# A two-axis attention block with a routed expert layer: values in four array quadrants, expert chunks by counts, weights split ahead, and one store of the attention's result

**Profiler page.** How to read it: one execution, slowest core, us unless ns; L and a number is a source line. 1 busy time by engine, 2 the same in 40 slices (tenths; PEclk the granted TensorE clock), 3 DMA queues, 4 the chain that set the end, 5 groups by cost and what they waited for, 6 DMA issues and landing times.

```text
span 5132.4 us, 140622 instructions
## 1 busy us (share of the span) xinstructions
PE 4601.3 (90%) x55208; PEld 4171.8 (81%) x55208; DVE 3398.0 (66%) x6200; ACT 2752.9 (54%) x6763; POOL 2055.5 (40%) x2131
## 2 busy tenths in 40 slices
PE   8999999999866659888888893899999999999997
PEld 7888888888765658778887883788898989898996
DVE  4656555656422237777787783787878787778786
ACT  5766666766522226566565562455454545455453
POOL 2222221222000015566666677344454545444455
PEclk9999999999888879888898896999999999999998
DMA  5555555555477676666665662101111111111000
GB/s 150 159 155 159 154 152 147 161 149 160 137 220 231 179 235 200 185 203 204 200 182 164 198 180 74 45 23 47 36 44 60 33 45 47 61 43 31 11 22 0
DMA packets 748718, 627.04 MB, mean 122 GB/s; under 512 B 380009, under 2 KB 719361, under 8 KB 743793
## 3 DMA queue, kind: packets, MB, share of 16 engines
q1 hardware_dynamic: 575728, 510.83, 33.6%
q0 software_dynamic: 40320, 74.98, 4.6%
q10 hardware_dynamic: 132096, 33.56, 3.4%
HBM read 334.49 MB, written 296.30 MB: 123 GB/s over the span
## 4 chain that ended last, share of the span: by engine, by line
PE 79%; issue 6%; DVE 6%; DMA 4%; POOL 3%; ACTq 1%; ACT 1%; SPq 0%; DVEq 0%; POOLq 0%
PE ps_s L768 17%; PE ps_t L783 16%; PE ps_p L645 9%; PE ps_t L609 9%; PE ps_s L584 5%; PE ps_p L652 4%; PE ps_t L596 4%; PE ps_p L617 3%; PE ps_p L707 3%; PE ps_p L677 3%; DMA v_in<-v_rows 3%; PE ps_s L677 2%; PE ps_t L677 1%; POOL slot_table L1340 1%; PE ps_p L747 1%
## 5 line engine op out<-in xcount | busy, mean ns | idle before, releaser
L783 PE MATMUL ps_t<-w_high,h_high 128*128 128x256 f32 x2560 | 728.0, 284 | 3.6 <-DVE h_low L1233 3.6
L783 PE MATMUL ps_t<-w_low,h_high 128*128 128x256 f32 x2560 | 712.0, 278 | 0.0
L783 PE MATMUL ps_t<-w_high,h_low 128*128 128x256 f32 x2560 | 711.8, 278 | 0.0
L930 ACT ACTIVATE h_raw<-ps_s,b 128x512 f32<-128x512 f32 x640 | 441.7, 690 | 442.1 <-PE ps_s L768 429.3
L1423 POOL DMA_INDIRECT xg<-x_rows,tok_g x336 | 381.0, 1134 | 688.7 <-issue 687.8
L1233 DVE TENSOR_TENSOR h_low<-h_raw,h_high 128x512 fp32r<-128x512 f32 x640 | 431.5, 687 | 320.5 <-ACT h_high L933 320.5
L804 ACT ACTIVATE c_ex<-c_sc,c_max 128x64 f32<-128x64 f32 x2048 | 502.3, 334 | 94.8 <-issue 77.3
L804 ACT ACTIVATE r_ex<-r_sc,r_max 128x64 f32<-128x64 f32 x2048 | 502.7, 334 | 37.0 <-DVE r_max L1005 34.3
L999 DVE TENSOR_TENSOR r_sc<-ps_s,masks 128x1024 f32<-128x1024 f32 x128 | 156.7, 1224 | 514.9 <-PE ps_s L584 514.9
L783 PEld LDWEIGHTS ps_t<-w_high,h_high 128*128 128x128 f32 x2560 | 481.7, 188 | 13.9 <-DVE h_low L1233 6.2
L783 PEld LDWEIGHTS ps_t<-w_low,h_high 128*128 128x128 f32 x2560 | 482.8, 189 | 3.4
(11 more groups left out here) (143 smaller groups left out, 10659.3 us busy)
## 6 DMA issues: line engine op xcount, KB each, us to landing
band<-in_bands SPq DMA_DIRECT2D x64, 768.0 KB, 4.2
v_rows<-v_st SPq DMA_DIRECT2D x256, 132.0 KB, 2.4
v_in<-v_rows SPq DMA_DIRECT2D x128, 264.0 KB
x_in<-in_x SPq DMA_DIRECT2D x128, 256.0 KB, 2.8
xb_rows<-xb_st SPq DMA_DIRECT2D x256, 128.0 KB, 2.7
q_cols<-r_q SPq DMA_DIRECT2D x128, 256.0 KB, 2.4
k_cols<-r_k SPq DMA_DIRECT2D x128, 256.0 KB, 2.3
lepe_rows<-big ACTq DMA_DIRECT2D x64, 512.0 KB, 8.4
```

Source lines behind the costliest of these rows:

```text
L783: last = nc.tensor.matmul(ps_t[:, C * i:C * i + C], x_[:, f, rows], w2_hl[par][w_][:, f, :], start=(k == 0), stop=(k == 3 * FB - 1))
L930: nc.scalar.activation(h_raw[:, f, :], ps_s[:, f % 2, :], ACT.Relu, bias=b1_sb[par][:, f:f + 1]).then_inc(relu_done, 1)
```

**Starting point.**

| | before |
|---|---|
| median of 3 runs | 5143.05 us (5132.69 to 5154.51) |
| profiled execution | 5134.11 us, its span 5132.4 us |
| TensorE busy | 4601.3 us, 90% of the span |
| VectorE busy | 3398.0 us, 66% |
| ScalarE busy | 2752.9 us, 54% |
| GpSimd busy | 2055.5 us, 40% |
| mean granted TensorE clock | 0.936 |
| HBM read, written | 334.49 MB, 296.30 MB |

**Task.**

```python
B, H, W, C = 8, 64, 64, 256          # 8 heads of 32
# attention first along W, then along H, plus a 5x5 depthwise convolution of v
q, k, v = x @ Wq.T + bq, (x @ Wk.T + bk) * scaling, x @ Wv.T + bv
lepe = conv_5x5_depthwise(v, Wlepe) + blepe
attn_w = softmax(einsum('bhqnd,bhknd->bhnqk', qr, kr) + mask_w)
v1 = einsum('bhnqk,bhknd->bhqnd', attn_w, vr)
attn_h = softmax(einsum('bqwnd,bkwnd->bwnqk', qr, kr) + mask_h)
out = einsum('bwnqk,bkwnd->bqwnd', attn_h, v1) + lepe
x = x + out @ Wo.T + bo              # the attention runs on layernorm(x)

# one expert of 8 for each of 32768 tokens, at most 5120 tokens an expert, on layernorm(x)
probs = softmax(t @ gate_w + gate_b)            # t: [32768, 256]
idx, prb = argmax(probs), max(probs)
pos = rank of the token among those of its expert
kept = pos < 5120
hmid = relu(buf @ w1 + b1)                      # w1: 8 x 256 x 1024
ybuf = hmid @ w2 + b2                           # w2: 8 x 1024 x 256
x = x + nan_to_num(ybuf[idx, pos] * prb * kept)
```

**Patch.** The sums of values (the second product of each attention) go to other places: the two lines and the two heads of a pair now use different row and column quarters of the array (head parity sets the column half, line the row half), and the order of output channels, of the stores of the row stage's result and of the loads of the convolution's result follow from it. The normalisation becomes two VectorE operations. The expert stage runs 71 chunks, as many as 32768 tokens in 8 experts can need, and a table made from the counts tells each chunk its slots and weights. The weights are split into halves by VectorE in the row stage, a part of 512 columns in every second step, stored to HBM, and brought in per chunk by an indirect DMA that skips what is there already. The column stage stores its result once, in the output tensor, and the experts gather from there.

```diff
+    USED = TOK // CHUNK + E - 1
+    TABLE = USED + RING
...
-    x2_t = nc.dram_tensor("x2_rows", [TOK, C], F32).ap()
     lg_t = nc.dram_tensor("gate_logits", [TOK, E], F32).ap()
+
+    w1_t = nc.dram_tensor("w1_halves", [E * P, 2 * HALF + FB], F32).ap()
+    w2_t = nc.dram_tensor("w2_halves", [E * P, 2 * HALF + C], F32).ap()
...
-        ps_o = ps_t[:, :].rearrange("p (t n) -> p t n", t=TT)[:, :, 0:VROW].rearrange(
-            "p t (n d) -> p t n d", n=HEADS)
+
+        ps_o = ps_t[:, :].rearrange("p (r t n) -> p t r n", r=2, t=TT)[:, :, :, 0:PARITY * VCOLS].rearrange(
+            "p t r (n d) -> p t r n d", n=PARITY)
...
+            def load_weights(u):
+
+                e, k = u // 8, u % 4
+                if u % 8 < 4:
+                    part = w1[e].rearrange("(c p) n -> p c n", p=P)[:, k // 2, PART * (k % 2):PART * (k % 2) + PART]
+                    sp.dma_start(w_raw[:, :], part).then_inc(w_load, 16)
+                else:
+                    part = w2[e].rearrange("(f p) n -> p f n", p=P)[:, FB // 4 * k:FB // 4 * (k + 1), :]
+                    sp.dma_start(w_raw[:, :].rearrange("p (f n) -> p f n", n=C), part).then_inc(w_load, 16)
+
+            def store_weights(u):
+                e, k = u // 8, u % 4
+                to = (w1_t if u % 8 < 4 else w2_t)[P * e:P * e + P, :]
+                sp.dma_start(to[:, PART * k:PART * k + PART], w_high[:, :].bitcast(F32)).then_inc(w_stored, 16)
+                sp.dma_start(to[:, HALF + PART * k:HALF + PART * k + PART], w_low[:, :].bitcast(F32)
+                             ).then_inc(w_stored, 16)
...
+                if s.valid and s.s % 2 == 1:
+                    sp.wait_ge(w_split, s.turn + 1)
+                    store_weights(s.turn)
+                    if s.turn + 1 < LAST // 2:
+                        load_weights(s.turn + 1)
...
-                    for h2 in range(2):
-                        sp.dma_start(by_column(v1_t, q, h2),
-                                     v1_st[64 * h2:64 * h2 + 64, q.par].rearrange("p t d n -> p t (d n)")
+                    for e in range(2):
+                        sp.dma_start(lines_by_column(v1_t, q)[:, :, PARITY * VCOLS * e:PARITY * VCOLS * (e + 1)],
+                                     v1_st[64 * e:64 * e + 64, q.par].rearrange("p l d n -> p l (d n)")
                                      ).then_inc(v1_stored[q.par], 16)
...
-                    sp.dma_start(lepe_in[:, q.par], token_rows(lepe_t, q)).then_inc(lepe_load[q.par], 16)
+                    for e in range(2):
+                        sp.dma_start(lepe_in[64 * e:64 * e + 64, q.par],
+                                     lepe_t[bass.ds(q.index * ST, ST), P * e:P * e + P].rearrange(
+                                         "(l h) c -> h l c", h=H)).then_inc(lepe_load[q.par], 16)
...
-                        for dram in (x2_t, out_t):
-                            sp.dma_start(tokens_cols(dram, q, s2), x2_st[64 * s2:64 * s2 + 64, q.par]
-                                         ).then_inc(x2_stored[q.par], 16)
+                        sp.dma_start(tokens_cols(out_t, q, s2), x2_st[64 * s2:64 * s2 + 64, q.par]
+                                     ).then_inc(x2_stored[q.par], 16)
...
-                            for e in range(2):
-                                for r in range(2):
-                                    n = 4 * c + 2 * i + e
-                                    rows = slice(64 * r, 64 * r + 64)
+                            for r in range(2):
+                                for e in range(2):
+                                    rows, heads = slice(64 * r, 64 * r + 64), slice(64 * e, 64 * e + 64)
                                     last = nc.tensor.matmul(
-                                        ps_o[rows, t, n, :], exT[rows, 2 * (2 * i + c) + t, 64 * e:64 * e + 64],
-                                        v[rows, t, :, n], start=True, stop=True)
+                                        ps_o[heads, t, r, 2 * c + i, :], exT[rows, 2 * (2 * i + c) + t, heads],
...
+            def chunk(h, par):
+                n = h * 2 + par
+
+                pe.wait_ge(fT_high_done, done(n))
+                pe.wait_ge(w1_load[par], h * 16 + 16)
...
-            def split_weights(e, par):
-                act.wait_ge(w_load, e * 32 + 32)
...
-                link(nc.vector.reciprocal(rec[:, :].rearrange("p (t n) -> p t n", t=TT), ps_o[:, :, :, KEY_DIM]))
-                nc.vector.tensor_tensor(
-                    dst, ps_o[:, :, :, 0:KEY_DIM],
-                    rec[:, :].rearrange("p (t n) -> p t n", t=TT).unsqueeze(3).broadcast_to(
-                        [P, TT, HEADS, KEY_DIM]), ALU.mult).then_inc(o_done, 1)
+                by_line = rec[:, :].rearrange("p (t r n) -> p t r n", t=TT, r=2)
+                link(nc.vector.reciprocal(by_line, ps_o[:, :, :, :, KEY_DIM]))
+                for r in range(2):
+                    last = nc.vector.tensor_tensor(
+                        dst[:, :, r], ps_o[:, :, r, :, 0:KEY_DIM],
+                        by_line[:, :, r].unsqueeze(3).broadcast_to([P, TT, PARITY, KEY_DIM]), ALU.mult)
+                last.then_inc(o_done, 1)
...
+                if s.valid and s.s % 2 == 0:
+                    need(dve, w_load, 16 * s.turn + 16)
+                    need(dve, w_stored, 32 * s.turn)
+                    settle(dve)
+                    link(nc.vector.tensor_copy(w_high[:, :], w_raw[:, :]))
+                    nc.vector.tensor_tensor(w_low[:, :], w_raw[:, :], w_high[:, :].bitcast(F32), ALU.subtract
+                                            ).then_inc(w_split, 1)
...
+            by_chunk = [P, TABLE, E]
+            first = t_base[:, :].unsqueeze(1).broadcast_to(by_chunk)
+            dve.wait_ge(t_made, 6)
+            link(v.tensor_scalar(t_count[:, :], r_run[:, :], float(CAP), None, ALU.min))
+            link(v.tensor_tensor(t_over[:, :, :], t_count[:, :].unsqueeze(2).broadcast_to([P, E, CHUNKS]),
+                                 t_fill[:, :].unsqueeze(1).broadcast_to([P, E, CHUNKS]), ALU.is_gt))
+            link(v.tensor_reduce(t_chunks[:, :], t_over[:, :, :], AX_X, ALU.add))
+            link(v.tensor_tensor_scan(t_base[:, :], ones[:, 0:E], t_chunks[:, :], 0.0, ALU.mult, ALU.add))
+            link(v.tensor_tensor(t_base[:, :], t_base[:, :], t_chunks[:, :], ALU.subtract))
+            link(v.tensor_tensor(t_from[:, :, :], t_n[:, :].unsqueeze(2).broadcast_to(by_chunk), first, ALU.is_ge))
+            link(v.tensor_reduce(t_expert[:, :], t_from[:, :, :], AX_X, ALU.add))
...
+            link(v.memset(t_same[:, 0:2], 0.0))
+            link(v.tensor_tensor(t_same[:, 2:TABLE], t_expert[:, 2:TABLE], t_expert[:, 0:TABLE - 2], ALU.is_equal))
+            link(v.tensor_scalar(t_expert[:, :], t_expert[:, :], float(P), float(-P), ALU.mult, ALU.add))
+            link(v.scalar_tensor_tensor(t_expert[:, :], t_same[:, :], float(NO_TOKEN), t_expert[:, :],
+                                        ALU.mult, ALU.add))
+            link(v.tensor_tensor(t_expert[:, :], t_expert[:, :], t_part[:, :].broadcast_to([P, TABLE]), ALU.add))
+            v.tensor_copy(weights_of[:, :], t_expert[:, :]).then_inc(tables_ready, 1)
...
+            scatter_tokens(0, RT // 4)
+
+            def take_weights(n):
+
+                for dst, src, landed in ((w1x, w1_t, w1_load), (w2x, w2_t, w2_load)):
+                    nc.gpsimd.indirect_dma_start(
+                        out=dst[n % 2][:, :].bitcast(F32), out_offset=None, in_=src,
+                        in_offset=bass.IndirectOffsetOnAxis(ap=weights_of[:, n:n + 1], axis=0),
+                        bounds_check=E * P - 1, oob_is_err=False).then_inc(landed[n % 2], 16)
+
+            def take_slots(n):
+                nc.gpsimd.indirect_dma_start(
+                    out=tok_g[:, n % RING].rearrange("p i c -> p (i c)"), out_offset=None,
+                    in_=slot_t.rearrange("(r i) c -> r (i c)", i=CT),
+                    in_offset=bass.IndirectOffsetOnAxis(ap=slots_of[:, n:n + 1], axis=0),
+                    bounds_check=(SLOTS + RING * CHUNK) // CT - 1, oob_is_err=False).then_inc(tok_load[n % RING], 16)
+
+            def gather(n):
+
+                pool.wait_ge(tok_load[n % RING], 16 * (n // RING + 1))
                 for i in range(CT):
                     nc.gpsimd.indirect_dma_start(
-                        out=xg[ring][:, i, :], out_offset=None, in_=x2_t,
-                        in_offset=bass.IndirectOffsetOnAxis(ap=tok_g[:, ring, i, 0:1], axis=0),
-                        bounds_check=TOK - 1, oob_is_err=False).then_inc(gathered[ring], 16)
-
-            def inverse_deviations(n, par):
+                        out=xg[n % RING][:, i, :], out_offset=None, in_=out_t,
+                        in_offset=bass.IndirectOffsetOnAxis(ap=tok_g[:, n % RING, i, 0:1], axis=0),
+                        bounds_check=TOK - 1, oob_is_err=False).then_inc(gathered[n % RING], 16)
+
+            pool.wait_ge(tables_ready, 2)
```

(115 more changed lines are left out.)

244 lines of the change are left out of this document (99 added, 145 removed).

**Forecast.** TensorE's program order was taken to bound both attention stages and the expert stage. 5143 - 214 + 20 + 25 - 115 - 65 = 4794 us, range 4700 to 4890 us.

**Effect.** Run time went down by 5.0%.

| | before | after |
|---|---|---|
| median | 5140.76 us (4 runs, 5132.69 to 5154.51) | 4883.36 us (4 runs, 4882.21 to 4892.97) |
| span of the profiled execution | 5132.4 us | 4880.5 us |
| TensorE busy | 4601.3 us, 90% | 4196.9 us, 86% |
| VectorE busy | 3398.0 us, 66% | 3327.4 us, 68% |
| HBM read, written, as the page has it | 334.49 MB, 296.30 MB | 645.79 MB, 292.67 MB |

The change is faster: the ratio is 0.9501, with an interval of 0.9477 to 0.9525. That is 257 us less, where 349 us less had been forecast.

What follows compares the result with a forecast made beforehand.

Steps and rivals of the forecast that it cites:

- nine chunks less: Expert stage: 71 chunks instead of 80 at 23.8 us each take away 214 us.
- the handover to the experts: Start of expert stage: table arithmetic and 8.6 MB of weights queued ahead of the gathers add perhaps 25 us.
- Seven changes of expert: Expert stage: an expert's 4.3 MB a buffer take 22 us at 194 GB/s, just within a chunk; 20 us allowed for lateness.
- Row stage: Row attention: values on four quadrants take about 1.15 us, not 2.19 us; 0.9 us for 128 steps, 115 us saved.
- the softmax chain at 9.15 us: Row stage: scores, mask, maximum, 3.93 us of exponentials and transposes would allow a step of about 9.15 us, against 10.05 us.
- VectorE's splitting: Row stage: splitting weights costs VectorE about 1.3 us in every second step and fits in its idle time.
- Column stage: Column attention: values shrink by 1.0 us, but waits for the normalised result and loads remain; 0.5 us a step, 65 us saved.
- The single store: Column stage: the store that goes was off TensorE's path; dropping it frees issue time of the queue.
- The strongest way to end slower: Weight gathers a chunk late, 71 times 5 us, attention gains nothing as DMA queues saturate: about 5190 us; slower at 0.02.

**Why the forecast had the direction and missed a quarter of the gain.**

The main cause of the result is the number of chunks. The change runs 71 chunks of 512 slots instead of 80. With ten chunks more the changed kernel took 5122.1 us instead of 4883.4 us, 23.9 us for each empty chunk by the total and 23.45 us by their pitch in the trace, so nine chunks less are worth about 210 us of the 257 us measured. The rest is what the attention stages gained (61 us in the row stage and 50 us in the column stage), 17 us around the convolution, less what the expert stage (56 us), the two ends of the kernel (20 us) and the handover to the experts (8 us) gave back. The measured 4883 us lies in the range that was given, 4700 to 4890 us, but 7 us from its end, and it lies there partly by luck: gains and savings that nobody had counted offset a quarter of the misses.

1. **Nine chunks less, forecast at 214 us.** Right in mechanism, and nearly in size. A full and an empty chunk issue the same matmuls, and TensorE bounds the stage: from the first to the last chunk's result it is busy 99% of the time before and 98% after. The 23.8 us that the forecast took for a chunk held the long chunks and the tail of the kernel too; the calm pitch before was 23.1 us, which makes nine chunks worth 208 us.

2. **Seven changes of expert, forecast at 20 us lost.** The size was nearly right, 28 us, and the cause was not. The loss (long chunks cost 52 us in the changed kernel, in seven pairs, and 24 us before, in six chunks about 4 us longer each) was put down to weights that come late, as 4.3 MB were expected to take 22 us at 194 GB/s. They landed about 14 us after the first issue, and TensorE waited less than 1 us for weights. The small slot table stood behind 4.3 MB of weights in GpSimd's queue, the gather of tokens waited for it (113.5 us in 15 waits), VectorE for the gathered rows (45.9 us) and TensorE for VectorE; after such waits the granted TensorE clock fell as well, to 0.97 on average in the window of the first two pairs. Without the weight bytes the kernel took 4828.4 us; with all bytes, but the slot table asked for ahead of the weights, 4837.1 us, and the clock was 1.00 in that window. So of the 55 us that the weights cost, 46 us were the order in the queue. The Trainium skill, page "DMA: Bandwidth & Descriptors", section "Two DMAs through the same engine are not ordered", says that within one queue of one DMA engine the descriptors start in order; the trace agrees, as the wait for the slot table was 8.1 us where weights had been queued just ahead of it, and the waits for it and, behind the first chunk, for the gathered rows were gone once the table was asked for first.

3. **The calm chunk, not in the forecast.** It takes about 0.4 us longer, 28 us over 70 chunks. TensorE's second product shows it: half of its 96 matmuls mostly took 5.5 to 5.7 us before and 5.8 us after, with no wait between them. It stays without the weight traffic (23.48 us a chunk), where TensorE is never idle and the granted clock is 1.00. Its cause is open. The weights lie differently in memory and the loop is unrolled by two; neither was tried by itself.

4. **Row stage, forecast at 0.9 us a step and 115 us.** This step failed in size; the stage gained 61 us. The value matmuls did shrink as forecast, from 2.19 us to 1.22 us, and half of the stage's gain is shown to be the four quadrants in turn: issued on two quadrants at a time again, the matmuls took 1.97 us, the calm step 9.8 us and the row stage 31 us more. The other 30 us go with the step from 2.19 us to 1.97 us (10.05 us to 9.8 us a step), which came with the new places of the products and which no run isolates. But only 0.57 us of the 0.97 us came through in a calm step (10.05 us to 9.48 us). The forecast's floor was the softmax chain at 9.15 us. It missed a second chain, the transposes and then ScalarE's copies of their results (exT for the exponentials, xnT for the input) and of the last q product (r_q), which gates the next q product: 0.36 us of wait in 117 steps. With r_q taken before xnT the calm step fell to 9.1 us and the kernel to 4860.4 us, which shows that chain as the binding one and that VectorE's splitting does not hold a calm step above 9.1 us. Another part, about 10 us, was lost in uneven steps: 26 of them took 9.5 to 10.1 us instead of 9.48 us, for a reason that was not tried, where the kernel before kept to 10.05 us in nearly all.

5. **Column stage, forecast at 65 us.** It gained 50 us, but not for the reason named. The quadrants are worth 6 us there between 1.97 us and 1.22 us: in calm steps VectorE is busy nearly without a gap, and in the steps with router work the step stayed at 12.0 us. The forecast took TensorE's 88% busy share as room for half of the gain; VectorE's 76% in the same window, with its own order, seems to have been the nearer limit: TensorE's wait for VectorE's normalised result rose from 62.8 us to 108.0 us. No run changed VectorE's work alone.

6. **The single store, forecast as off the path.** That was wrong. Stored twice again, with the experts gathering from the scratch tensor, the kernel took 4905.7 us, 22 us more, of which 15 us lie in the column stage and there in the seven steps that load an image: TensorE waited 64.4 us in them for the attention's first result, against 48.6 us with one store. The store is off the path in a calm step; where SyncE's issue stands still beside the load of an image, it stands ahead of loads that TensorE needs. Some 29 us of the column stage's gain remain that no run isolates (the new layout of its loads, the normalisation in two operations, and the change from 2.19 us to 1.97 us are in it).

7. **The ends.** The handover to the experts cost 8 us, where 25 us had been forecast: VectorE's table arithmetic took 7.2 us beside GpSimd's own work, GpSimd spent 5.3 us on issuing the first four weight transfers, and these landed while it scattered slots, which takes it some 30 us anyway. Not foreseen were 10 us at the start and 10 us at the end. At the start SyncE issues ten more DMAs before the first load of x, which begins at 18.1 us instead of 11.7 us, and TensorE's first instruction starts at 28.1 us instead of 19.0 us. At the end about 5 us pass in transfers that move nothing and that GpSimd issues ahead of the last scatters; the other 6 us come behind the last scatter, in the instruction by which GpSimd drains before the kernel ends (8.8 us instead of 3.0 us). Why that one is longer is open.

Added up, the forecast was too high by 54 us in the rows, 15 us in the columns, 28 us for the calm chunk, 8 us at the changes of expert, 6 us in the price of a chunk and 20 us at the ends, 131 us; the convolution stage (17 us in this profile and 11 to 15 us in the variants; cause not tried) and the handover (17 us) gave back 34 us. The difference is 97 us, the 349 us forecast against the profiled 252 us.

The strongest way to end slower that was named, late weights in most chunks and full queues in the attention stages, didn't come: TensorE waited for weights once, for 0.9 us, and the row stage became shorter although its DMA traffic rose from 155 to 201 GB/s. Its price of 5190 us does not follow from its terms either: 71 times 5 us are 355 us, and with nothing gained in the attention 5143 - 214 + 25 + 355 is 5309 us.

**What to carry to other kernels.**

When a piece of a back-to-back engine shrinks, look for every wait that it hid: list all that must be done before each of the engine's next instructions, not only the longest chain. In a queue that serves small and urgent transfers along with bulk ones, put the small ones first; here it was worth 46 us with no byte less. Before calling a store free, look at the steps in which the queues are full, and price ten DMA issues ahead of the first load as time of the whole kernel.

**What was not expected of the hardware.**

- 64 fp32 matmuls of 64x64 by 33 columns took 2.19 us when the same two diagonal quadrants alternate, 1.97 us when one diagonal pair is used for 32 of them and the other pair for the rest (their results also lie at other places than in the first case), and 1.22 us over all four in turn. The 64 score matmuls, with half the rows and twice the columns, took 1.16 us. In these two cases with four places in turn it is nearly one price for an instruction, 18 to 19 ns.
- An indirect DMA whose rows are all skipped still landed only 2.2 us (median, the first weights) to 2.9 us (the second) after its issue began, and took GpSimd 1.0 to 1.5 us and 0.3 us between two of them.
- An indirect DMA's skipped rows stand in the profile's HBM read figure (645.79 MB with and without the weight bytes) and not in its packets (696.24 MB and 635.64 MB).
- GpSimd's last instruction, a drain, took 3.0 us before the change, 8.8 us after it and 5.2 us with ten chunks more.
